# Gated linear attention on one core: q without zero padding in quadrant tiles, heads by pairs of batches, k raised on VectorE

### Which function is being tuned?

```python
def _gla_scan(q, k, v, g):                  # one head: q, k, g (T, 64), v (T, 128)
    def step(S, inp):
        qt, kt, vt, gt = inp
        S = jnp.exp(gt)[:, None] * S + kt[:, None] * vt[None, :]
        return (S, qt @ S)
    return jax.lax.scan(step, S0, (q, k, v, g))[1]

# attention, 4 heads: scale = 64 ** -0.5
q, k, v = (x @ Wq) * scale, x @ Wk, x @ Wv            # split into heads
g = log_sigmoid(x @ gk_w1 @ gk_w2 + gk_b) / 16.0
o = gla_scan(q, k, v, g)                              # per batch and head
o = o * rsqrt(mean(o * o, axis=-1) + 1e-5) * rms_w
o = (o * silu(x @ Wg)) @ Wo
x = layernorm(x + o)

# feed-forward
h = silu((x @ w1.T) * w1_s) * ((x @ w2.T) * w2_s)
h = gelu((h @ h1.T) * h1_s)
h = gelu((h @ h2.T) * h2_s)
out = layernorm(x + (h @ w3.T) * w3_s)
```

### What does the change do?

`q2` holds q once, without zeros; the level product and the product of q with the state are made per head on 64 rows and 64 columns of TensorE (a quadrant), and the scores of the two head parities go to two banks. Raising q and starting q are one instruction on 128 partitions instead of two on 64. Raising k moves from GpSimd to VectorE, right behind that of q. Heads are squared, gated and summed two batches at a time. All levels but the first use the same two banks, so each waits for the copy of the level before; level 0 uses one of the heads' banks and waits for `o_free`. The order of TensorE's list is shifted (two token groups between levels 0 and 1), `rounded` has two buffers, and the lists of ScalarE and VectorE follow.

```diff
-        bank_lev = [bank_x] + [bank_s[l % 2] for l in range(LEVELS - 1)]
+        bank_lev = [(bank_x, bank_o[0])] + [tuple(bank_s)] * (LEVELS - 1)
...
-        q2 = a_("q2", [P, G, 2, C])
-        att = a_("att", [P, G, 2, SUB])
+        q2 = a_("q2", [P, G, C])
+        att = a_("att", [P, 2, G, SUB])
...
+            def level(t, l, first):                                  # TensorE
                 s = 1 << l
-                pe.wait_ge(q_ready, t * NQ + HP + l)
+                wait_alone(pe, q_ready, t * NQ + HP + l)
                 if l == 0:
-                    pe.wait_ge(g_out, t * NG + 7)
+                    wait_alone(pe, g_out, t * NG + 7)
+                    if not first:
+                        wait_alone(pe, o_free, t * 2)
                 else:
-                    pe.wait_ge(k_ready, t * LEVELS + l)
-                    if l < 3:
-                        pe.wait_ge(diag_out, t + 1)
+                    wait_alone(pe, k_ready, t * LEVELS + l)
+                    if l == 1:
+                        wait_alone(pe, diag_out, t + 1)
                     else:
-                        pe.wait_ge(lev_out, t * LEVELS + l - 1)
+                        wait_alone(pe, lev_out, t * LEVELS + l)
                 for g in range(G):
                     for c in range(NSUB):
-                        right = q2[:, g, :, sub(c)].rearrange("p h (n s) -> p h n s", s=2 * s)[:, :, :, s:2 * s]
-                        last = nc.tensor.matmul(ps[sub(c), bank_lev[l], g * SUB:(g + 1) * SUB], k[:, g, sub(c)],
-                                                right, start=True, stop=True)
+                        for par in range(2):
+                            right = q2[head(par), g, sub(c)].rearrange("p (n s) -> p n s", s=2 * s)[:, :, s:2 * s]
+                            last = nc.tensor.matmul(ps[sub(c), bank_lev[l][par], g * (SUB // 2):(g + 1) * (SUB // 2)],
+                                                    k[head(par), g, sub(c)], right, start=True, stop=True)
...
             def attend_state(t, b):
...
+                        for par in range(2):
+                            bank, cols = o_cols(b, 2 * hp + par)
+                            last = nc.tensor.matmul(ps[sub(c), bank, cols], q2[head(par), g, sub(c)],
+                                                    state[head(par), c, g, :], start=False, stop=True,
+                                                    skip_group_check=True)
...
             def tile(t, first=False, last=False):                    # TensorE
                 token_group(t, 0)
-                level(t, 0)
+                level(t, 0, first)
                 diag(t, first)
                 token_group(t, 1)
-                level(t, 1)
                 token_group(t, 2)
+                level(t, 1, first)
                 token_group(t, 3)
-                level(t, 2)
                 token_group(t, 4)
+                level(t, 2, first)
                 token_group(t, 5)
+                token_group(t, 6)
                 if not first:
                     transpose_o(t - 1, 0)
-                level(t, 3)
-                token_group(t, 6)
+                level(t, 3, first)
                 token_group(t, 7)
                 if not first:
                     project_o(t - 1, 0)
                     transpose_o(t - 1, 1)
-                level(t, 4)
+                level(t, 4, first)
+                if not first:
+                    project_o(t - 1, 1)
+                    transpose_o(t - 1, 2)
                 if not last:
                     pe.wait_ge(x_split, t + 2)
                     nxt(0)
...
             def raise_q(t, l):                                       # VectorE
...
-                for par in range(2):
-                    rows = head(par)
-                    left = total(l)[rows].rearrange("p g (n two) -> p g n two", two=2)[:, :, :, 0:1]
-                    right = q2[rows, :, par, :].rearrange("p g (n s) -> p g n s", s=2 * s)[:, :, :, s:2 * s]
-                    op = nc.vector.tensor_tensor(right, right, left.to_broadcast([HK, G, n, s]), ALU.mult)
-                op.then_inc(q_ready, 1)
+                left = total(l).rearrange("p g (n two) -> p g n two", two=2)[:, :, :, 0:1]
+                right = q2[:].rearrange("p g (n s) -> p g n s", s=2 * s)[:, :, :, s:2 * s]
+                nc.vector.tensor_tensor(right, right, left.to_broadcast([P, G, n, s]), ALU.mult).then_inc(q_ready, 1)
+
+            def raise_k(t, l):
...
+                right = total(l).rearrange("p g (n two) -> p g n two", two=2)[:, :, :, 1:2]
+                left = k[:].rearrange("p g (n s) -> p g n s", s=2 * s)[:, :, :, 0:s]
+                nc.vector.tensor_tensor(left, left, right.to_broadcast([P, G, n, s]), ALU.mult).then_inc(k_ready, 1)
...
             def level(t, l):
                 dve.wait_ge(lev_done, t * LEVELS + l + 1)
                 raise_q(t, l)
+                raise_k(t, l)
                 if l == 0:
                     diagonal(t)
                 scores_out(t, l)
...
+            def heads_out(t, i):
+                dve.wait_ge(g_out, g_vg(t, 4 + 2 * i + 1) + 1)
+                dve.wait_ge(sq_done, t * 2 + i + 1)
+                both = lambda rows: by_parity(rows[:, 2 * i:2 * i + 2, :].rearrange("p b n -> p (b n)"))
+                nc.vector.tensor_tensor(both(og), ps[:, bank_o[0]:bank_o[1] + 1, :].rearrange("p r (h n) -> p r h n", n=HV),
+                                        both(gate), ALU.mult).then_inc(o_free, 1)
+                nc.vector.tensor_reduce(ssum[:, i * 2 * H:(i + 1) * 2 * H], sq[:].rearrange("p (h n) -> p h n", n=HV),
                                         AX, ALU.add).then_inc(o_out, 1)
```

More of the change, by code:

```diff
@@ L154, in build @@
         kt = a_("kt", [P, G, C])
-        sq = a_("sq", [P, DV])
+        sq = a_("sq", [P, 2 * DV])
         gk1_a = a_("gk1_a", [P, KC, P], F32R)
@@ L162, in build @@
         rms = a_("rms", [P, 1])
-        rounded = a_("rounded", [P, CW], F32R)
+        rounded = a_("rounded", [P, 2, CW], F32R)
         stage = a_("stage", [P, 2, CW])
@@ L248, in build @@
         kt_out = sem("kt_out")
+        own_done = sem("own_done")
         o_done = sem("o_done")
         sq_done = sem("sq_done")
+        o_free = sem("o_free")
         o_out = sem("o_out")
@@ L314, in pair, with by_parity, rrms_at @@
             return rows.rearrange("p (h b) c -> p h b c", h=HP)[:, :, 2 * i:2 * i + 2, :]
+        def by_parity(rows):
+            return rows.rearrange("p (h r n) -> p r h n", r=2, n=HV)
+        def rrms_at(b, h):
+            at = (b // 2) * 2 * H + (h % 2) * H + (b % 2) * HP + h // 2
+            return rrms[:, at:at + 1]
         def g_vg(t, j):
@@ L354, in tile_loads @@
                     sp.dma_start(xs[:], xT[bass.ds(t + 1, 1)].rearrange("o p c n -> (o p) c n")).then_inc(x_in, 16)
-                else:
-                    stage_piece(t, 2)
-                    stage_piece(t, 3)
+                stage_piece(t, 2)
+                stage_piece(t, 3)
                 if not first:
@@ L489, in transpose_k @@
             def transpose_k(t, hp):
-                pe.wait_ge(lev_out, t * LEVELS + LEVELS - 1 + hp)
+                pe.wait_ge(lev_out, t * LEVELS + LEVELS)
                 pe.wait_ge(k_ready, t * LEVELS + LEVELS)
@@ L493, in transpose_k, with o_cols @@
                     g = hp * B + b
-                    last = nc.tensor.transpose(ps[:, bank_s[1 - hp], b * P:(b + 1) * P], k[:, g, :], ident)
+                    last = nc.tensor.transpose(ps[:, bank_s[hp], b * P:(b + 1) * P], k[:, g, :], ident)
                 last.then_inc(kt_done, 1)
+            def o_cols(b, h):
+                at = (b % 2) * (H // 2) * HV + (h // 2) * HV
+                return bank_o[h % 2], slice(at, at + HV)
             def attend_own(t, b, first):
-                wait_alone(pe, lev_out, t * LEVELS + LEVELS)
@@ L500, in attend_own @@
-                if b < 2:
+                if b == 0:
+                    wait_alone(pe, lev_out, t * LEVELS + LEVELS)
                     wait_alone(pe, g_out, g_vg(t, 4))
                     if not first:
-                        wait_alone(pe, y_out, t * B - 1 + b)
-                else:
-                    wait_alone(pe, o_out, t * B + b - 1)
+                        wait_alone(pe, y_out, t * B)
+                elif b == 2:
+                    wait_alone(pe, o_free, t * 2 + 1)
                 for h in range(H):
@@ L507, in attend_own @@
                     g, par = (h // 2) * B + b, h % 2
+                    bank, cols = o_cols(b, h)
                     for c in range(NSUB):
-                        nc.tensor.matmul(ps[sub(c), bank_o[b % 2], h * HV:(h + 1) * HV],
-                                         att[sub(c), g, par, :], v[sub(c), b, h * HV:(h + 1) * HV],
-                                         start=h == 0, stop=False, skip_group_check=True)
-            def attend_state(t, b):
[L515 to L518, removed]
-                    for c in range(NSUB):
```

(158 more changed lines are left out.)

32 lines of the change are left out of this document (7 added, 25 removed).

### What did one profiled run look like?

How to read it: one execution, slowest core, us unless ns; L and a number is a source line. 1 busy time by engine, 2 the same in 40 slices (tenths; PEclk the granted TensorE clock), 3 DMA queues, 4 the chain that set the end, 5 groups by cost and what they waited for, 6 DMA issues and landing times.

```text
span 1137.3 us, 20586 instructions
## 1 busy us (share of the span) xinstructions
PE 1052.4 (93%) x7928; PEld 877.6 (77%) x7928; DVE 679.1 (60%) x1235; ACT 441.4 (39%) x738; POOL 109.3 (10%) x115
## 2 busy tenths in 40 slices
PE   6888888888888899799999999999999999999997
PEld 4677676767676777688888888888888888888886
DVE  6787878687878787753553543643633734634524
ACT  3455454545455554431341331431522511512511
POOL 3221212121212222000000000000000000000000
PEclk8999999999999999999999999999999999999999
DMA  7580202020202021700000000000000000000000
GB/s 265 230 264 10 80 0 87 0 88 0 88 0 88 0 70 35 307 1 1 1 19 1 1 18 0 0 18 0 0 18 0 18 0 0 18 0 0 19 1 20
DMA packets 16949, 50.22 MB, mean 44 GB/s; under 512 B 1745, under 2 KB 10385, under 8 KB 16145
## 3 DMA queue, kind: packets, MB, share of 16 engines
q1 hardware_dynamic: 16912, 49.72, 12.5%
HBM read 45.52 MB, written 15.73 MB: 54 GB/s over the span
## 4 chain that ended last, share of the span: by engine, by line
PE 77%; DVE 12%; issue 5%; ACT 4%; SPq 1%; DMA 1%; DVEq 1%; POOL 0%; ACTq 0%; POOLq 0%
PE ps L639 51%; PE ps L401 10%; PE ps L717 5%; PE ps L453 3%; DVE q L1008 2%; PE ps L520 2%; PE ps L509 1%; DVE q L993 1%; ACT og L821 1%; DVE x_lo L983 1%; DVE rounded L1150 1%; DVE og L1102 1%; DVE small L1103 1%; PE ps L537 1%; ACT decay L775 1%
## 5 line engine op out<-in xcount | busy, mean ns | idle before, releaser
L925 ACT ACTIVATE hf<-ps,scales 128x512 f32<-128x512 f32 x128 | 88.0, 688 | 342.3 <-PE ps L639 342.2
L639 PE MATMUL ps<-ha_hi,wh1r 128*128 128x512 f32 x512 | 200.0, 391 | 0.0
L639 PE MATMUL ps<-ha_lo,wh1r 128*128 128x512 f32 x512 | 199.3, 389 | 0.0
L639 PE MATMUL ps<-hb_lo,wh2r 128*128 128x512 f32 x512 | 199.2, 389 | 0.0
L639 PE MATMUL ps<-hb_hi,wh2r 128*128 128x512 f32 x512 | 199.2, 389 | 0.0
L1263 DVE CAST ha_hi<-hf 128x512 fp32r<-128x512 f32 x64 | 27.4, 428 | 158.2 <-ACT hf L925 158.2
L639 PEld LDWEIGHTS ps<-ha_hi,wh1r 128*128 128x128 f32 x512 | 96.1, 188 | 22.7 <-issue 1.9
L639 PEld LDWEIGHTS ps<-hb_hi,wh2r 128*128 128x128 f32 x512 | 96.1, 188 | 20.0
L639 PEld LDWEIGHTS ps<-hb_lo,wh2r 128*128 128x128 f32 x512 | 96.1, 188 | 20.0
L639 PEld LDWEIGHTS ps<-ha_lo,wh1r 128*128 128x128 f32 x512 | 96.1, 188 | 19.5
L1263 DVE CAST hb_hi<-hf 128x512 fp32r<-128x512 f32 x64 | 31.9, 499 | 126.8 <-ACT hf L925 126.8
(11 more groups left out here) (138 smaller groups left out, 1869.3 us busy)
## 6 DMA issues: line engine op xcount, KB each, us to landing
stage<-dw SPq DMA_DIRECT2D x32, 352.0 KB, 3.3
dw<-in_wh SPq DMA_DIRECT2D x2, 4096.0 KB, 27.6
xs<-in_xT SPq DMA_DIRECT2D x8, 512.0 KB, 3.9
xtok<-in_x SPq DMA_DIRECT2D x8, 512.0 KB, 3.8
wh1r<-dw SPq DMA_DIRECT2D x1, 4096.0 KB, 14.6
wh2r<-dw SPq DMA_DIRECT2D x1, 4096.0 KB, 15.1
out<-x SPq DMA_DIRECT2D x7, 512.0 KB, 2.9
dw<-in_w SPq DMA_DIRECT2D x1, 3072.0 KB, 14.1
```

Source lines behind the costliest of these rows:

```text
L639: last = nc.tensor.matmul(dst, as_is(w[:, c, m * P:(m + 1) * P]), as_is(half[:, c, :]), start=c == 0 and half is h_hi, stop=c == n - 1 and ...
L925: nc.scalar.activation(hf[:, m % 2, :], ps[:, m % 4, :], ACT.Gelu, scale=scales[:, layer + 1, m:m + 1]).then_inc(gelu_done, 1)
```

### How fast was the old version?

| | before |
|---|---|
| time, median of three runs | 1137.91 us |
| time of the profiled execution | 1139.21 us |
| span of the profiled execution | 1137.3 us |
| PE, PEld busy in the span | 1052.4 us, 877.6 us |
| DVE, ACT, POOL busy in the span | 679.1 us, 441.4 us, 109.3 us |
| stretch 186.80 to 240.00 us: PE, DVE, ACT, POOL busy | 46.15, 40.63, 28.44, 12.11 us of 53.20 |
| granted TensorE clock in that stretch | 0.94 |

### Did it help?

Run time went down by 4.2%.

| | before | after |
|---|---|---|
| time, median of four runs | 1138.74 us | 1091.07 us (1089.36 to 1093.77) |
| ratio, 95% interval | | 0.9579 (0.9530 to 0.9628) |
| span of the profiled execution | 1137.3 us | 1092.0 us |
| a middle tile (VectorE's means of the heads to the next) | 58.0 us | 49.2 us |

What follows compares the result with a forecast made beforehand. TensorE is busiest in a tile, with VectorE's order setting its waits. Per tile 2.5 + 0.9 waits, 1.4 state product, 1.2 slow clock, less 1.4 new waits: 4.6 us, 36 over eight tiles; predicted 1102 us, 1084 to 1124.

Steps and rivals of the forecast that it cites:

- q in one instruction: Raising q in each attention tile: one instruction on 128x512 takes 689 ns, where two on half the partitions took 872 ns each.
- k on VectorE: Per level of a tile, VectorE spends about 1.4 us on q and k together, where q alone took 1.7.
- The wait at level 1: TensorE's 2.48 us wait goes, through the diagonal's earlier copy and two token groups ahead, with most slowing behind it.
- what stays: Level 0 waits for the heads' banks about as late as its replaced 2.1 us wait; VectorE's split of x still delays TensorE.
- the clock: TensorE's slow clock in a tile: about 1.2 us of it goes.
- 2.5 + 0.9 and 1.4: TensorE's waits per tile: 2.5 + 0.9 us go, about 1.4 us of new waits come.
- Over eight tiles: The 4.6 us gained per attention tile counts in all eight tiles of the first 470 us, making 36 us.
- The state product in quadrants: The product of q with the state runs like the new-state product, 12.5 us against 19.7, saving 1.4 us a tile.
- The way to the other side: Levels wait for VectorE's whole round; TensorE stalls 2 us more in four levels a tile, about 1165 us; slower 0.06.

### Why was the prediction right in the end and short in its sum?

The main cause of the gain is that q is started (its first product, by the decays) and raised in one VectorE instruction over 128 partitions instead of two over 64, which holding q without zeros allows. With that alone put back the kernel took 1137.58 us beside a kernel before of 1143.24 us (ratio 0.9969), against 1091.07 beside 1138.74 with the whole change (0.9579). A middle tile took 58.0 us before, 49.2 after and 55.0 with q in halves, so 5.8 of its 8.8 us hang on this alone; the total goes back further because the first tile then ended at 82.7 us, where it ended at 72.9 before. Of the other 3.0 us the product of q with the state was tried alone; the level products in quadrants, the banks and the heads by pairs were not.

- **q in one instruction, right.** The prediction took 0.69 us for the whole product, and it takes 0.688 us. A half takes 0.685 us when nothing runs beside it, so a half saves nothing, and eight instructions of 0.69 us left VectorE's list in each tile.
- **k on VectorE, a term that was worth next to nothing.** The prediction counted as gain that q and k together would take 1.4 us a level where q alone had taken 1.7. They do take 1.4 us, but moving k did not bring it. With k back on GpSimd and q whole the kernel took 1095.99 us (0.9590), the same: the product of q then takes 1.386 us beside GpSimd's, as long as q and k in turn on VectorE. A middle tile was 0.8 us longer there and the first tile ended 3.9 us earlier. The Trainium skill, "SBUF — State Buffer", section "SBUF: two separate sides", says that GpSimd and a VectorE operation with two inputs in SBUF hold a shared port one at a time, the later one blocked to the end. The trace agrees, with q ending 0.55 us after k in two levels, whether it had begun 1.04 or 0.63 us before k's end.
- **The wait at level 1, right in size.** TensorE's wait of 2.5 us for the diagonal's copy ahead of level 1 went as forecast. The prediction gave two reasons, the earlier copy and the two token groups now ahead of level 1; with the order of before put back alone only 0.6 us of it returned, so most of it was not the order. With q in halves and k on GpSimd as well it returned once in 300 us (2.1 us), so what else of the change took it stays open. The new order as a whole is worth about 8 us of 1100 (0.9651 without it) when q is whole, and nothing measurable when q is in halves and k is on GpSimd (0.9987 with the old order of work, 0.9998 with the new).
- **The step that failed: "what stays", and the clock.** The prediction let the waits at level 0 and at the split of x stand. They fell from 2.2 to 1.5 us and from 2.4 to 0.9. With q in halves alone they are 3.0 and 1.7 us: two starts of q stand in front of the one and a raising in front of the other, 0.69 us each. The other 0.7 us at the split of x is the split itself, which took 1.90 us beside GpSimd's raising of k and takes 1.21 us now. What the prediction did sum came out as it said: 2.5 + 0.8 us of waits gone and 1.3 new, against 2.5 + 0.9 and 1.4. All waits of TensorE's products in a middle tile fell by 4.4 us, from 9.1 to 4.7, not by 2.0, and the missing 2.4 are 0.7 at level 0, 1.5 at the split of x and 0.2 at the low-rank product of the decays. The clock held 1.00 for the whole tile where it had been 0.94, with 0.66 around the end of the wait at level 1 and 0.63 behind that at the split of x; that is 2.8 us by difference against the 1.2 taken. With 1.6 for the state product the tile lost 8.8 us (58.0 to 49.2), not 4.6. With q in halves alone the waits were 8.6 us again, TensorE was busy for 46.3 us instead of 44.6, and the tile took 55.0 us.
- **"Over eight tiles" was wrong the other way, and the sum came near by luck.** Five middle tiles gained 8.8 us each, but by the times of VectorE's means of the heads the first tile ended 3.5 us later than before, the second gained 4.4 us and the last 0.6. That brought the total to 45 us in the profiled executions, near the 36 forecast; eight times 8.8 us would have given about 1068 us, below the stated range, so two errors partly cancelled. In the first two tiles ScalarE, whose list now begins with the rounding of staged weights, stood waiting for their load, 4.1 us up to 27.3 us and 8.3 us up to 81.6 us (that load took 26 us, while large copies ran). The wait does not explain the first tile: with k back on GpSimd it was 6.4 us there, and the tile ended at 72.5 us. The granted clock from 50 to 60 us was 0.61 after the change and 1.00 before; what brought that stays open.
- **The state product in quadrants, mechanism right.** It shrank by 1.6 us a tile as forecast (1.4), of which 0.6 comes back as a wait for the heads' bank. Over all 128 rows again the kernel took 1097.20 us (0.9621, 0.9581 to 0.9660), about 5 us more, with an interval that overlaps that of after.
- **The way to the other side did not come.** Levels that wait for VectorE's whole round, copy included, hardly cost anything: over 300 us one wait of 0.6 us stands there. A round at the later levels takes about 2.1 us (0.69 for q, 0.69 for k, 0.72 for the copy) and fits under the products put between the levels.

### What carries over to other kernels?

Where an in-order engine feeds the busiest one, count how many of its instructions stand in front of each wait; here an instruction taken off its list was paid back at each wait that it preceded, and again in the clock where a long wait went. Before splitting an elementwise product by partitions, look at what half the partitions cost, and before moving one to GpSimd, add up what the neighbour loses. Compare the stages as well as the total: a gain in the middle tiles and a loss in the first can hide each other, as they did here.

### What did the runs show of the hardware?

- A VectorE product of two tensors took 0.685 us on 64 partitions and 0.688 us on 128, with 512 elements in each partition.
- Such a product beside one of GpSimd's took 1.386 us instead of 0.688 in the mean, and ended 0.55 us after it in two levels of one tile.
- 64 level products on 64 x 64 quadrants with 32 columns took 1.14 us, 32 on 128 rows with 64 columns 1.15 to 1.17; for 128 columns quadrants cut 1.97 us to 1.19.
- VectorE's split of x, with two inputs in SBUF too, took 1.90 us when begun 0.81 us before the end of GpSimd's raising of k, and 1.21 us with nothing beside it.
- The granted clock was 0.66 from 192 to 197 us, around the end (at 193.2 us) of a TensorE wait of 2.5 us, and 0.63 from 215 to 218 us, behind one of 2.4 us, in the kernel before; with q in halves 0.65 from 193.4 to 198 us, behind one of 3.0 us, and 1.00 from 216 to 228 us, with waits of 1.7 and 1.9 us in it; 1.00 through the whole tile in the kernel after, whose longest wait is 1.5 us. A granted clock between the levels of 1.2 and 2.4 GHz is the mean of a stretch that has both.
